# DVE's per-row-tile scalar sums in three helpers become one wide multiplication and one wide addition

## The edit

In three places a loop of eight `scalar_tensor_tensor` instructions, each on one 128x128 row tile with a per-partition scalar pointer, is replaced by one `tensor_tensor` multiplication on 128x1024, whose second operand is the column of eight scalars read with a zero stride along the features, and one `tensor_tensor` addition (in `affine` a multiplication) on 128x1024 in place. DVE waits on a new semaphore between the two.

```diff
+        def each(t, at, nt=UT):
+            return t[:, at:at + nt].rearrange("p (t o) -> p t o", o=1).broadcast_to([P, nt, P])
...
 affine
-                    for j in range(nt):
-                        last = dve.scalar_tensor_tensor(sq2[:, j, :], sq[:, j, :], norm_p.rs[:, j:j + 1],
-                                                        row["L2_gnn_gamma"][:, :], ALU.mult, ALU.mult)
-                    last.then_inc(Q("normed"), 1)
+                    dve.tensor_tensor(sq2[:, 0:nt, :], sq[:, 0:nt, :], each(norm_p.rs, 0, nt), ALU.mult
+                                      ).then_inc(Q("np_scaled"), 1)
+                    dve.wait_ge(Q("np_scaled"), u.done)
+                    dve.tensor_tensor(sq2[:, 0:nt, :], sq2[:, 0:nt, :], over(row["L2_gnn_gamma"], nt), ALU.mult
+                                      ).then_inc(Q("normed"), 1)
...
 sum2
-                    for j in range(nt):
-                        last = dve.scalar_tensor_tensor(n_u2[:, j, :], n_u1[:, j, :], rs[:, UT + j:UT + j + 1],
-                                                        xinh[1][:, j, :] if self.edges else a2_row[:, :],
-                                                        ALU.mult, ALU.add)
-                    last.then_inc(Q("u2_ready"), 1)
+                    dve.tensor_tensor(n_u2[:, 0:nt, :], n_u1[:, 0:nt, :], each(rs, UT, nt), ALU.mult
+                                      ).then_inc(Q("u2_scaled"), 1)
+                    dve.wait_ge(Q("u2_scaled"), u.done)
+                    dve.tensor_tensor(n_u2[:, 0:nt, :], n_u2[:, 0:nt, :],
+                                      xinh[1][:, 0:nt, :] if self.edges else over(a2_row, nt), ALU.add
+                                      ).then_inc(Q("u2_ready"), 1)
...
 sum1
-                    for j in range(nt):
-                        last = dve.scalar_tensor_tensor(n_u1[:, j, :], psA[:, j * P:(j + 1) * P], rs[:, j:j + 1],
-                                                        xinh[0][:, j, :] if self.edges else row["L1_gnn_b_self"][:, :],
-                                                        ALU.mult, ALU.add)
-                    last.then_inc(Q("u1_ready"), 1)
+                    dve.tensor_tensor(n_u1[:, 0:nt, :], tiles(psA, nt), each(rs, 0, nt), ALU.mult
+                                      ).then_inc(Q("u1_scaled"), 1)
+                    dve.wait_ge(Q("u1_scaled"), u.done)
+                    dve.tensor_tensor(n_u1[:, 0:nt, :], n_u1[:, 0:nt, :],
+                                      xinh[0][:, 0:nt, :] if self.edges else over(row["L1_gnn_b_self"], nt), ALU.add
+                                      ).then_inc(Q("u1_ready"), 1)
```

## What the kernel has to compute

```python
def _layernorm(x, axis=-1, eps=1e-05):
    m = jnp.mean(x, axis=axis, keepdims=True)
    v = jnp.var(x, axis=axis, keepdims=True)
    return (x - m) / jnp.sqrt(v + eps)

x = _layernorm(x + L0(x))   # three graph convolutions with batch norm
x = _layernorm(x + L1(x))   # x @ w_self.T + b_self + mean over neighbours of x @ w_neigh.T
x = _layernorm(x + L2(x))   # four graph convolutions; inside, a norm with gamma and beta
x = _layernorm(x + L3(x))   # h = relu(x @ w_self1 + ...); h @ w_self2 + ... + b2
```

## Baseline

| | |
|---|---|
| median of 3 runs | 5225.66 us (5225.14 to 5232.08) |
| the profiled execution's own time | 5225.5 us |
| its span in the profile | 5223.7 us |
| DVE busy | 3674.7 us (70%), 8374 instructions |
| PE busy | 3362.9 us (64%) |
| POOL busy | 3198.0 us (61%) |
| ACT busy | 2640.0 us (51%) |
| DVE busy in 2800 to 3200 us / 3200 to 3600 us | 348.08 us / 396.44 us of 400 |
| node bodies (line 1523 on the nodes) | from 2116.1 to 4157.2 us |
| edge bodies (line 1523 on the edges) | from 4682.5 to 5159.6 us |

### One profiled run, no edit

The page is one execution under the profiler, slowest core; times in us unless marked ns, Lnnn a source line. Parts: engine busy times, 40 slices in busy tenths (PEclk is TensorE's granted clock), DMA queues, the critical chain, the costliest instruction groups (busy, mean ns, idle before and its releaser), DMA issues. The chain is left out here.

```text
span 5223.7 us, 68450 instructions
## 1 busy us (share of the span) xinstructions
PE 3362.9 (64%) x17768; PEld 2566.7 (49%) x17768; DVE 3674.7 (70%) x8374; ACT 2640.0 (51%) x5467; POOL 3198.0 (61%) x2832
## 2 busy tenths in 40 slices
PE   0884444434344674777777766667778778867886
PEld 0332443333344563666666655555656544435564
DVE  7884545545588683787888889999888712238884
ACT  0001544545433573687787755555777722215654
POOL 0753758767576765775666577675777444415665
PEclk9996666666566785898899988888888889989998
DMA  3321324333355553332333322223444322225552
GB/s 120 105 88 36 105 85 130 123 104 125 106 191 183 179 198 100 110 117 99 109 117 118 102 99 99 101 96 103 153 167 172 131 95 85 87 96 176 177 184 85
DMA packets 238466, 633.84 MB, mean 121 GB/s; under 512 B 60749, under 2 KB 91306, under 8 KB 237409
## 3 DMA queue, kind: packets, MB, share of 16 engines
q1 hardware_dynamic: 152920, 477.53, 25.7%
q0 software_dynamic: 81536, 152.95, 10.4%
q10 hardware_dynamic: 3856, 1.64, 0.1%
HBM read 374.85 MB, written 258.59 MB: 121 GB/s over the span
## 5 line engine op out<-in xcount | busy, mean ns | idle before, releaser
L852 POOL DMA_INDIRECT raw<-tab_z,slot_idx x588 | 674.8, 1148 | 287.8 <-issue 179.0
L747 DVE BATCH_NORM_STATS2 n_st<-n_u 128x6 f32<-128x256 f32 x1960 | 695.9, 418 | 56.9 <-POOL n_u L1344 41.1
L812 PE MATMUL wide<-w_L_gnn_W,agg 128*128 128x128 f32 x2352 | 485.8, 390 | 346.8 <-DVE agg L1177 339.4
L852 POOL DMA_INDIRECT raw<-tab_g,slot_idx x588 | 558.7, 950 | 218.2 <-issue 164.6
L1414 PE MATMUL wide<-n_x3T,ws 128*128 128x512 f32 x980 | 524.1, 671 | 182.5 <-ACT n_x3T L1457 182.5
L812 PEld LDWEIGHTS wide<-w_L_gnn_W,agg 128*128 128x128 f32 x2352 | 451.1, 294 | 380.9 <-DVE agg L1177 324.0
L1177 DVE TENSOR_TENSOR_SCAN agg<-same,agg,wide 128x1024 f32<-128x1024 f32 (+1 forms) x192 | 440.3, 2293 | 274.0 <-PE wide L988 252.2
L1430 PE MATMUL wide<-ws,n_hT 128*128 128x128 f32 x3920 | 561.9, 312 | 25.7 <-ACT n_hT L1470 25.5
L1430 PEld LDWEIGHTS wide<-ws,n_hT 128*128 128x128 f32 x3920 | 556.1, 230 | 32.1 <-ACT n_hT L1470 29.9
L852 POOL DMA_INDIRECT raw<-tab_a,slot_idx x392 | 377.3, 963 | 144.8 <-issue 109.4
L1414 PEld LDWEIGHTS wide<-n_x3T,ws 128*128 128x128 f32 x980 | 197.3, 214 | 407.1 <-ACT n_x3T L1457 206.0
(11 more groups left out here) (230 smaller groups left out, 7583.1 us busy)
## 6 DMA issues: line engine op xcount, KB each, us to landing
xinh<-xs_x SPq DMA_DIRECT2D x120, 512.0 KB, 5.7
n_xin<-in_x_dram SPq DMA_DIRECT2D x98, 512.0 KB
out_dram<-n_out SPq DMA_DIRECT2D x98, 512.0 KB
tab_z<-outr SPq DMA_DIRECT2D x72, 512.0 KB, 3.0
xs_x<-xnew SPq DMA_DIRECT2D x72, 512.0 KB, 2.8
tab_a<-outr SPq DMA_DIRECT2D x72, 512.0 KB, 2.8
tab_g<-outr SPq DMA_DIRECT2D x72, 512.0 KB, 2.8
xinh<-tab_a SPq DMA_DIRECT2D x48, 512.0 KB
```

Source lines behind the costliest of these rows:

```text
L747: return dve.bn_stats(st[:, pair, :], src[:, j:j + 2, :].rearrange("p t f -> p f t"))
L812: last = pe.matmul(dst[:, j * P:(j + 1) * P], lhs[:, j, :], rhs, start=True, stop=True)
L852: pool.indirect_dma_start(out=raw[p][:, j, :], out_offset=None, in_=self.table, in_offset=bass.IndirectOffsetOnAxis(ap=column(self.idx, u. ...
```

## Timing with the edit

The kernel needs nearly the same time, 0.39% more.

The change makes the kernel slower by 21 us: 5246.49 us median of 7 runs (5240.03 to 5252.44) against 5225.14 us of the kernel before beside it, a ratio of 1.0039 (95% interval 1.0028 to 1.0049). The profiled execution took 5246.49 us, its span 5244.7 us.

The account below looks back on a forecast made before the run. It took DVE's sums, on a ring with TensorE and ACT, to bound node bodies. Sums 81 us plus affine 8 us made 89 us, less some 25 us: about 65 us slower, 5290 us, between 5245 and 5325 us.

Parts of the forecast that it names:

- a ring of steps that wait for each other: Node body: DVE's sum3 waits 4.21 us for TensorE, ACT 5.87 us for DVE; nearly every microsecond of sum2 and sum1 lengthens it.
- bare price: Two wide instructions take about 2.5 us, 0.33 us more than eight narrow: 81 us for sum2 and sum1, 8 us for affine.
- the 4.97 us of the narrow sum2: Sum2's eight instructions looked dearer only because POOL's 2.36 us addition runs meanwhile and one of the eight waits for it.
- should wait just as long: The wide operations read two SBUF operands just as the narrow ones do, so their waits should stay the same.
- some 25 us taken back: Taken off the 89 us: fewer instructions caught at their edges, and not all edge bodies bound by DVE; about 65 us slower.
- way to the other side: Long multiplication holds POOL off; sum2 falls to 2.5 us, 148 us saved against 49 us lost, about 5127 us; faster: chance 0.12.

## Review

### Why the prediction had the direction right and the size three times too large

The main cause of the 21 us is the price of two wide instructions over eight narrow ones, 2.47 us from start to end against 2.15 us for each sum where nothing catches them, that is, where they do not wait for one of POOL's instructions. It is paid in the bodies of the loop in which the nodes run beside the hops (stages of gathered rows) h5 and h6 (26.4 us) and h8 (11.5 us), and in those of the edges (12.7 us). In h8 sum1's addition is also caught by POOL in more than half of the bodies (a mean of 3.36 us for 2.43 us). In the 21 bodies of the hop h7 34.6 us come back, because there the wide forms change the order in which DVE and POOL meet.

- The prediction said that sum2 and sum1 lie on a ring of steps that wait for each other, so that nearly all of their time lengthens a body, by 0.33 us for each of the two. In h5 and h6 that came out: the two sums took 0.56 us longer and a body 0.60 us. But TensorE's time goes into the same bodies: with sum1 alone made wide the sums took 0.28 us longer there and a body only 0.02 us, while TensorE's matmuls were busy 0.29 us less, at a mean granted clock of 0.909 of full speed instead of 0.896 (TensorE's two levels are 2.4 and 1.2 GHz). In all seven kernels that were compared with the one before, the change of the sums and the change of that busy time add up to the change of an h5 or h6 body within 0.1 us; no run changed the clock by itself. In h8 the step does not hold: the two sums took 1.20 us longer and a body 0.41 us.
- It put the bare price at 0.33 us a sum and 89 us in all. A sum that nothing caught took 2.47 us instead of 2.14 us, so the price was right (its own 2.5 us less 2.15 us would have made 0.35 us). With POOL's additions shortened to an eighth, the wide sums cost 74.8 us over the narrow ones; 17 us of that are the longer matmuls in h5 and h6 (0.39 us in 44 bodies).
- It said that the 4.97 us of the narrow sum2 hold POOL's addition, not its own work. Right in the cause: with POOL's additions shortened, the mean of the narrow instruction fell from 533 to 369 ns. The body that it read was a rare one: in 42 of the 44 bodies of h5 and h6 sum2 took 3.10 to 3.12 us.
- The step that failed is that the wide operations "should wait just as long", with some 25 us taken back. By the forecast's own 89 us the give-back was 89 - 21 = 68 us. In h5 and h6 they did wait about as long (3.10 us became 3.40 us in most bodies), but in h7's 21 bodies sum2 stopped waiting: 6.51 us became 2.43 us. At the forecast's 0.99 us a body (0.33 us for each of the two sums and for affine) h7 should have cost 21 us, and it gained 34.6 us: 55 of the 68 us.
- The reason lies in POOL's gathers (indirect DMAs that it issues), which the prediction left out. A wide multiplication that begins just ahead of a gather holds it: 1.99 us instead of 0.94 us. That moves POOL's two additions behind sum2. No edit does it alone: with sum2 alone wide the kernel took 5263.7 us and sum2 7.21 us in h7, with sum1 alone wide 5269.7 us and 6.98 us, with affine alone wide 5242.7 us and 6.74 us. With sum2 and affine wide it took 5196.6 us, against 5228.8 us before, and sum2 2.43 us.
- The prediction's way to the other side, that a long multiplication keeps POOL off and sum2 falls to 2.5 us, is thus what happened, but in 21 bodies instead of 123 and through the gather. It also left out the opposite: sum1, which never waited as long as it read PSUM, got an addition from SBUF that does. With it sum1 took 4.20 us for 2.14 us in h7, and sum1's wide form on top of the other two is the difference between 5196.6 and 5246.5 us.
- So the direction was in part luck. Sum1's wide form cost 30.3 us in h7 (437.37 us became 467.70 us), where its bare price would be 21 times 0.33 us, 7 us. By this estimate the catch that the prediction left out is worth 23 us, and without it the change would have been about even.

The Trainium skill, page "SBUF — State Buffer", section "SBUF: two separate sides", says that a VectorE operation with two SBUF inputs and a GpSimd operation that reads SBUF share one pair of ports, and that whichever starts first keeps it for its whole instruction. The trace agrees where one addition is concerned: sum2 waits for POOL's addition that began 0.24 us ahead of it (2.37 us), and POOL's addition took 2.63 us when sum2's addition had begun first. In the trace POOL's second addition (2.34 us) then ran ahead of sum2 too, although it began 2.08 us behind sum2's start.

Left open: why TensorE's granted clock in h5 and h6 differs from kernel to kernel; why the bodies of h8 take over only a third of the sums' longer time; whether h7 would stay in the better order with affine narrow, once entered; and whether sum2 and sum1 made wide without affine would enter it. The last two were not tried.

### What to carry to other kernels

Before merging narrow instructions, count which operands of each new instruction lie in SBUF: a fused operation that read PSUM and one row became here a multiplication that does not wait for POOL and an addition that does. Eight narrow instructions of two operations each, which overlap at their ends (2.15 us), were cheaper than two wide ones (2.47 us), so a gain has to come from somewhere else. And where two engines can catch each other, compare what starts first in each stage's bodies, before and after: here sum2 and affine made wide lost 40 and 14 us alone and gained 32 us together, and sum1 made wide on top lost some 50 us.

### What the runs showed of the hardware

- A wide float32 operation of VectorE on two SBUF operands holds not only POOL's additions but its gathers. A gather, an indirect DMA issued on POOL, that began 0.1 to 0.9 us into a wide instruction of sum2 or affine that POOL had not caught itself (1.2 us) came out 0.81 to 0.82 us behind that instruction's end, in all 169 such cases of the traces: one that began 0.1 to 0.3 us into it took 1.75 to 1.89 us instead of 0.94 us. One that began beside the eight narrow instructions of sum2 took 0.94 to 1.27 us in the kernel before.
- The other way round, a gather that began 0.48 us ahead of the wide multiplication ran its 0.94 us, the addition behind it took POOL's full speed (2.36 us), and the multiplication came out at 6.23 us. POOL's next instruction got in although the multiplication had begun before it (0.48 us), and so did the one behind that (2.34 us).
- A multiplication with the scalars at a zero stride costs what one with a plain row costs: 1.225 us for 128x1024 float32 in affine, where neither was caught.
